# Low parts of nine tables taken from a copy that TensorE makes in PSUM; dense features loaded by dimension; weights split later

## The chip, the cores and the metric

One core of one Trainium2 chip runs the kernel. The metric is the device time of one execution in microseconds (us). TensorE is called PE here, VectorE DVE, ScalarE ACT, GpSimd POOL, and the queue of SyncE, which issues most of the DMAs, SP.

## What is computed

A batch of 2048 samples has 26 sparse features (a row number into a table of 128-wide rows each) and one dense feature vector of 128. The 27 vectors of a sample are multiplied with each other, the 351 products of different vectors go with the dense features through three layers.

```python
e = stack([tbl_f[ids[:, f]] for f in range(26)], axis=1)          # 2048 x 26 x 128
combined = concatenate([dense[:, None, :], e], axis=1)            # 2048 x 27 x 128
inter = einsum('bfd,bgd->bfg', combined, combined)[:, iu, ju]     # 351 pairs
z = concatenate([dense, inter], axis=1)
h = concatenate([z, dense], axis=1)                               # 607 columns
h = maximum(h @ W_top1 + b_top1, 0)                               # 512
h = maximum(h @ W_top2 + b_top2, 0)                               # 256
y = h @ W_top3
```

## The kernel before

**Tiling.** The batch is cut into 8 blocks of 256 samples, each of 2 tiles of 128. `X` holds one block as [dimension, sample, feature]. Two kinds of feature reach it. The 17 features of `GROUPS`, and the dense one (column 0, in group 0), come by tile: POOL issues one indirect DMA for each feature and tile (272 in all, L379) into one of 3 slots of `rows`, SP loads the dense tile into the same slot, PE transposes them by group (`transposes`, L754) and ACT or DVE copies each group to `X` (`group_out`, L286). The nine features of `KEPT`, whose tables are small, are held whole in SBUF: a table has 8 or 10 chunks, DVE (in block 0 for the last two chunks ACT) makes a one-hot mask of 125 x 256 for each chunk, and PE multiplies it with the rounded part `table_hi` and the rest `table_lo` (`select`, L723), 2 matmuls a chunk. The result is copied to `X` by ACT (`select_out`, L444).

**Splitting.** In block 0 a table arrives raw, ACT rounds it (`split_table`, L428), and DVE subtracts the rounded table from the raw one, both from SBUF (`split_table`, L575), once for each table, and then makes that table's masks. The weights of the layers are split in the same way (`split_weights`, L433 and L580); they lie in the room of raw tables, so SP loads them after those tables are split.

**A block.** PE multiplies the pairs of each sample in four units of four quarters (`gram`, L775: 16 small products a quarter). DVE folds these out of PSUM into `pairs` (`fold`, L629), PE transposes `pairs` (`pair_transposes`, L787), and three layers follow (`layer1`, `layer2`, `layer3`). They are computed while PE works on the next block: the order on each engine is written out by hand, and semaphores hold an instruction until what it needs is there. In the last block the dense products of layer 1 (`last_dense`, L836) come after all gram units.

**Order around the change.** In block 0, PE does the selects of nine tables, from the fourth on each followed by one group's transposes of tile 0. ACT's round j there is: round table j+3, `select_out(0, j)`, masks of table j+2, `groups_out(0, j-3)`. Then come the row numbers for two id pairs, the weights, the five groups of tile 1, and the rounded dense block. PSUM has 8 banks; tile 0's groups alternate between banks 7 and 4 (`TR_BANKS`, L75). A select of table j waits for the copy-out of table j-2 (`s_sel_out`).

## Time and profile before

| | |
|---|---|
| median of 3 runs | 376.73 us (375.38 to 379.59) |
| the profiled execution | 375.78 us, its span 374.0 us |
| PE matmul busy | 343.7 us (92%) |
| DVE busy | 302.1 us (81%) |
| ACT busy | 177.6 us (48%) |
| POOL busy | 263.8 us (71%) |

The span runs from the first to the last instruction of the trace; 1.8 us of the profiled execution lie around it. Matmuls are pipelined, so the durations of neighbours overlap and their spacing is shorter than the duration of one. POOL's share is of busy time only; the short pause behind each of its DMAs counts as idle.

### The profile page before, as it was taken

The page shows a single profiled execution, that of the slowest core. Times are in us where ns is not written, and L with a number is a line of the kernel's source. Part 1 is how long each engine was busy: PE and PEld are TensorE (multiplying, and loading weights), DVE is VectorE, ACT ScalarE, POOL GpSimd, SP SyncE. Part 2 cuts the span into 40 slices and gives each one's busy share as a digit, 9 for nine tenths or more (in the row PEclk, how much of TensorE's full clock was granted, in tenths as well). Part 3 has the DMA queues.
Part 4 walks back from the last instruction along what each step waited for, and adds up shares of the span by engine and source line. Part 5 has one row for each costly group of instructions (what it writes and reads, how often), then busy time and mean ns, then how long its engine had stood idle before and what let it go on. Part 6 is the DMA issues. An engine that isn't in the chain of part 4 may idle for free.

```text
span 374.0 us, 14497 instructions
## 1 busy us (share of the span) xinstructions
PE 343.7 (92%) x6276; PEld 312.1 (83%) x6276; DVE 302.1 (81%) x935; ACT 177.6 (48%) x293; POOL 263.8 (71%) x276
## 2 busy tenths in 40 slices
PE   2798869999989999999999999899999999999957
PEld 1797758998789978999789977799789987999746
DVE  1889788997889959998799959899589968994461
ACT  5489882444434542544534542444523543354403
POOL 5888777777777777777777777777777777777200
PEclk9999969999999999999999999999999999999999
DMA  7997653243332433243332433133332332122100
GB/s 160 257 259 195 164 126 80 56 114 85 87 87 58 105 93 90 51 106 94 85 88 59 102 102 83 51 93 93 80 107 57 85 88 80 53 56 53 31 4 0
DMA packets 20391, 34.74 MB, mean 93 GB/s; under 512 B 7651, under 2 KB 10357, under 8 KB 20328
## 3 DMA queue, kind: packets, MB, share of 16 engines
q0 software_dynamic: 8704, 17.84, 21.5%
q1 hardware_dynamic: 11624, 15.98, 14.6%
q8 instruction: 49, 0.80, 0.9%
q14 instruction: 14, 0.11, 0.1%
HBM read 33.79 MB, written 0.01 MB: 90 GB/s over the span
## 4 chain that ended last, share of the span: by engine, by line
PE 76%; SPq 9%; DVE 5%; DMA 3%; ACT 3%; issue 3%; ACTq 0%
PE ps L798 17%; PE ps L744 17%; PE ps L745 15%; PE ps L781 13%; PE ps L766 9%; DVE pairs L641 4%; DMA w1p<-in_b 3%; SPq L332 3%; SPq L313 2%; SPq L338 2%; PE ps L792 2%; PE ps L832 2%; ACT X L387 1%; PE ps L846 1%; DVE pairs L655 1%
## 5 line engine op out<-in xcount | busy, mean ns | idle before, releaser
L379 POOL DMA_INDIRECT rows<-in_tbl,idx x272 | 263.6, 969 | 84.9 <-issue 80.5
L609 DVE TENSOR_SCALAR onehot<-ps 125x256 fp32r<-125x256 f32 x590 | 200.7, 416 | 0.2 <-DVEq L596 0.2
L744 PE MATMUL ps<-onehot,table_hi 125*128 125x256 f32 x608 | 159.4, 298 | 6.0 <-DVE onehot L609 4.2
L745 PE MATMUL ps<-onehot,table_lo 125*128 125x256 f32 x608 | 153.3, 288 | 0.0
L744 PEld LDWEIGHTS ps<-onehot,table_hi 125*128 125x128 f32 x608 | 118.9, 196 | 12.9 <-issue 11.7
L745 PEld LDWEIGHTS ps<-onehot,table_lo 125*128 125x128 f32 x608 | 119.5, 196 | 0.0
L451 ACT COPY X<-ps 128x256 f32<-128x256 f32 x72 | 48.5, 697 | 96.9 <-PE ps L745 64.3
L781 PE MATMUL ps<-X 128*32 128x26 f32 x4096 | 58.6, 195 | 9.0 <-issue 5.9
L781 PEld LDWEIGHTS ps<-X 128*32 128x32 f32 x4096 | 46.3, 111 | 24.3 <-issue 15.2
L570 DVE COPY X<-ps 128x512 f32<-128x512 f32 x28 | 33.5, 1196 | 39.4 <-PE ps L766 39.4
L387 ACT COPY X<-ps 128x384 f32<-128x384 f32 (+1 forms) x52 | 54.6, 1055 | 13.1 <-PE ps L766 12.7
L766 PE MATMUL ps<-ident,rows 128*128 128x128 f32 x288 | 46.1, 283 | 4.9 <-ACT X L387 4.6
L766 PEld LDWEIGHTS ps<-ident,rows 128*128 128x128 f32 x288 | 32.6, 143 | 6.8 <-issue 5.0
L641 DVE STREAM_TRANSPOSE pairs<-ps 128x64 f32<-128x64 f32 x182 | 27.4, 222 | 7.1 <-PE ps L781 6.9
L391 ACT ACTIVATE ps<-ids_i,shift 125x512 f32<-125x512 int32 (+1 forms) x37 | 22.8, 631 | 15.9 <-DVE onehot L609 15.9
L798 PE MATMUL ps<-pairs_T_hi,w1p_hi 123*128 123x256 f32 (+1 forms) x84 | 23.8, 283 | 0.0
L798 PE MATMUL ps<-pairs_T_lo,w1p_hi 123*128 123x256 f32 (+1 forms) x84 | 23.6, 281 | 0.0
L798 PE MATMUL ps<-pairs_T_hi,w1p_lo 123*128 123x256 f32 (+1 forms) x84 | 23.6, 281 | 0.0
L480 ACT ACTIVATE h_hi<-ps 128x256 fp32r<-128x256 f32 x32 | 12.3, 385 | 21.9 <-PE ps L798 18.5
L488 ACT ACTIVATE h<-ps,b_sb 128x256 f32<-128x256 f32 x16 | 7.6, 473 | 27.3 <-PE ps L798 25.0
L798 PE MATMUL ps<-h_hi,w_hi 128*128 128x256 f32 x56 | 19.2, 344 | 0.0
L573 DVE TENSOR_TENSOR table_lo<-raw,table_hi 125x1024 fp32r<-125x1024 f32 (+1 forms) x9 | 11.5, 1282 | 9.4 <-ACT table_hi L431 9.3
(60 smaller groups left out, 296.2 us busy)
## 6 DMA issues: line engine op xcount, KB each, us to landing
ids_i<-in_ids_kept SPq DMA_DIRECT2D x31, 250.0 KB
rows<-in_tbl,idx POOLq DMA_INDIRECT x272
raw<-in_tbl SPq DMA_DIRECT2D x7, 448.0 KB
raw<-in_tbl SPq DMA_DIRECT2D x2, 560.0 KB
rows<-in_dense SPq DMA_DIRECT2D x16, 64.0 KB
w1d<-in_w SPq DMA_DIRECT2D x2, 256.0 KB, 10.5
w_raw<-in_w SPq DMA_DIRECT2D x1, 512.0 KB, 14.1
w1p<-in_w SPq DMA_DIRECT2D x2, 246.0 KB
```

The source lines that it names most:

```text
L379: nc.gpsimd.indirect_dma_start(out=rows[:, t % SLOTS, GATHERED.index(col), :], out_offset=None, in_=tables[col - 1], in_offset=bass.Indire ...
L387: return nc.scalar.copy(dst, src)
L391: return nc.scalar.activation(dst, src, func, bias=shift[0:ROWS_P, at_c:at_c + 1])
L451: nc.scalar.copy(X[:, :, 1 + KEPT[j]], selected(j)).then_inc(s_sel_out, 1)
L570: return nc.vector.tensor_copy(dst, src)
L609: nc.vector.tensor_scalar(onehot[0:ROWS_P, q % RING, :], ps[0:ROWS_P, ID_BANKS[i // 2 % 2], half], float(c), None, ALU.is_equal).then_inc( ...
L641: nc.vector.transpose(pairs[:, :, a:a + 32], src).then_inc(s_fold, 1)
L744: nc.tensor.matmul(selected(j), table_hi[0:ROWS_P, AT[f] + c, :], hot, start=c == 0, stop=False)
L745: nc.tensor.matmul(selected(j), table_lo[0:ROWS_P, AT[f] + c, :], hot, start=False, stop=c == last_c).then_inc(s_used, 1)
L766: last = nc.tensor.transpose(ps[:, TR_BANKS[t % 2][g], j * TILE:(j + 1) * TILE], rows[:, t % SLOTS, GATHERED.index(col), :], ident[:, :])
L781: last = nc.tensor.matmul(ps[32 * s:32 * s + 32, GRAM_BANKS[u], j * COLS:(j + 1) * COLS], X_flat[:, a:a + 32], X[:, b, 0:COLS], start=True ...
L798: last = nc.tensor.matmul(dst, w, x, start=s, stop=e)
```

## The change

- **Tables.** Each table is cut in parts of up to 4 chunks (`PARTS`, 20 in all). PE copies the rounded part to PSUM bank 7 (`copy_part`: one product with a rounded identity), and DVE subtracts from the raw part what lies in PSUM (`split_part`), each part followed by three masks. There is one bank: copy k waits until the subtraction of part k-1 is done. In block 0, PE issues a copy behind each half of a select.
- **Tile 0.** Bank 7 is taken, so the five groups of tile 0 all go through bank 4 (`TR_BANKS_FIRST`).
- **Dense.** The host hands over the dense features transposed. SP loads them by block into `dense_sb` (2 buffers), ACT copies a block to column 0 of `X` (`dense_to_X`) and rounds it from `dense_sb`; group 0 has three features, and PE's dense transposes are gone.
- **Weights.** ACT's `split_weights` stands behind tile 1's groups, DVE's behind the masks of three more tables. SP loads all weights behind one wait.
- **Last block.** The four dense products of layer 1 stand between the gram quarters.

```diff
+SPLIT_CHUNKS = 4
+PARTS = [(i, c, min(c + SPLIT_CHUNKS, CHUNKS[f])) for i, f in enumerate(KEPT) for c in range(0, CHUNKS[f], SPLIT_CHUNKS)]
-GROUPS = [[0, 6, 12, 18], [1, 5, 9, 13], [10, 15, 20], [11, 16, 21, 26], [22, 23, 24]]
+GROUPS = [[6, 12, 18], [1, 5, 9, 13], [10, 15, 20], [11, 16, 21, 26], [22, 23, 24]]
+TR_BANKS_FIRST = [4, 4, 4, 4, 4]
+HI_BANK = 7
...
+        def tr_bank(t, g):
+            return TR_BANKS[t % 2][g] if t else TR_BANKS_FIRST[g]
...
             sp.dma_start(idx[:, 0, :], ids_v[:, 0]).then_inc(s_idx0, 16)
+            sp.dma_start(ident[:, :], identity).then_inc(s_ident, 16)
             sp.dma_start(pick_raw[:, :, :], pick).then_inc(s_pick, 16)
...
-            sp.wait_ge(s_lo, tables_under(w1d_at, 8 * HID1))
+            sp.wait_ge(s_lo, parts_of(tables_under(w1d_at, WEIGHTS_END - w1d_at)))
...
+            def dense_to_X(n):
+
+                act.wait_ge(s_dense[n % 2], 16 * (n // 2 + 1))
+                nc.scalar.copy(X[:, :, 0], dense_sb[:, n % 2, :])
...
+                        if j == 3:
+                            dense_to_X(0)
                         if 3 <= j < 3 + NG:
                             groups_out(0, j - 3)
                     row_numbers(PE_PAIRS)
                     row_numbers(PE_PAIRS + 1)
+                    groups_out(1, 0, 1, 2, 3, 4)
                     split_weights()
-                    groups_out(1, 0, 1, 2, 3, 4)
                     dense_T_out(0)
...
                     h1_out(n - 1, 3, M1_BANKS[3])
                     if not odd:
                         row_numbers(pair + 2)
+                    dense_to_X(n)
+                    dense_T_out(n)
                     groups_out(2 * n, 2)
...
-            def split_table(i):
-                dve.wait_ge(s_hi, i + 1)
-                a, b = AT[KEPT[i]], AT[KEPT[i]] + CHUNKS[KEPT[i]]
-                minus(table_lo[0:ROWS_P, a:b], raw[i][0:ROWS_P], table_hi[0:ROWS_P, a:b]).then_inc(s_lo, 1)
+            def split_part(i, c0, c1):
+
+                dve.wait_ge(s_hi_copy, PARTS.index((i, c0, c1)) + 1)
+                a = AT[KEPT[i]]
+                rounded = ps[0:ROWS_P, HI_BANK, 0:(c1 - c0) * DIM].rearrange("p (c d) -> p c d", d=DIM)
+                nc.vector.tensor_tensor(table_lo[0:ROWS_P, a + c0:a + c1], raw[i][0:ROWS_P, c0:c1], rounded,
+                                        ALU.subtract).then_inc(s_lo, 1)
...
-                if n == 0:
-                    split_weights()
                 masks(n, NS + 1)
                 if n:
+                    dense_T_rest(n)
                     groups_out(2 * n + 1, 1, 3)
                 masks(n, NS + 2)
+                if n == 0:
+                    split_weights()
+                    dense_T_rest(n)
-                dense_T_rest(n)
                 masks(n, NS + 3)
...
+            def copy_part(k):
+
+                i, c0, c1 = PARTS[k]
+                a = AT[KEPT[i]]
+                pe.wait_ge(s_hi, i + 1)
+                if k:
+                    pe.wait_ge(s_lo, k)
+                nc.tensor.matmul(ps[0:ROWS_P, HI_BANK, 0:(c1 - c0) * DIM], ident_r[0:ROWS_P, 0:ROWS_P],
+                                 table_hi[0:ROWS_P, a + c0:a + c1].rearrange("p c d -> p (c d)"),
+                                 start=True, stop=True).then_inc(s_hi_copy, 1)
...
             pe.wait_ge(s_pick_r, 1)
             pe.wait_ge(s_first_r, 1)
-            for k in range(2):
-                first_row_numbers(k)
+            first_row_numbers(0)
+            pe.wait_ge(s_ident_r, 1)
+            copy_part(0)
+            first_row_numbers(1)
+            copy_part(1)
+            copy_part(2)
+            copied = 3
...
                     for j in range(NS):
-                        select(0, j)
+                        for half in range(2):
+
+                            while copied < parts_of(j + 1):
+                                copy_part(copied)
+                                copied += 1
+                            select(0, j, half, 2)
+                            if copied < len(PARTS):
+                                copy_part(copied)
+                                copied += 1
...
                 transposes(t + 1, 2)
+                if not more:
+                    last_dense(n, 0)
                 gram(n, 1, 2)
...
+                else:
+                    last_dense(n, 3)
                 gram(n, 2, 2)
...
                 for q in range(4):
                     gram(n, 3, q)
             last = BLOCKS - 1
-            last_dense(last, 0, M1)
             pair_transposes(last)
```

**Where instructions stand.** A row gives the line, the operation, output and inputs with shape, a count where it repeats, and the semaphores it waits for. At the program's start PE does this before:

```order
L718 MATMUL ps<-first_r,pick_r 125x256 [waits s_first_r,s_pick_r]
L718 MATMUL ps<-first_r,pick_r 125x256 x7
L744 MATMUL ps<-onehot,table_hi 128x256 [waits s_hot,s_lo]
L745 MATMUL ps<-onehot,table_lo 128x256
L744 MATMUL ps<-onehot,table_hi 128x256
```

And this after the change (L751 is `copy_part`, L776 and L777 are the select):

```order
L739 MATMUL ps<-first_r,pick_r 125x256 [waits s_first_r,s_pick_r]
L739 MATMUL ps<-first_r,pick_r 125x256 x3
L751 MATMUL ps<-table_hi,ident_r 125x512 [waits s_hi,s_ident_r]
L739 MATMUL ps<-first_r,pick_r 125x256 x4
L751 MATMUL ps<-table_hi,ident_r 125x512 [waits s_lo,s_hi] x2
L776 MATMUL ps<-onehot,table_hi 128x256 [waits s_hot,s_lo]
```

Three copies stand ahead of the first select, and the third is of the second table.

At the end of the selects of block 0, PE goes from the eighth table to the ninth, before:

```order
L744 MATMUL ps<-onehot,table_hi 128x256
L745 MATMUL ps<-onehot,table_lo 128x256
L766 MATMUL ps<-ident,rows 128x128 [waits s_tr_act,s_rows0_4]
L766 MATMUL ps<-ident,rows 128x128 x2
L744 MATMUL ps<-onehot,table_hi 128x256 [waits s_hot,s_sel_out,s_lo]
```

And after (L795 are the transposes of a group):

```order
L776 MATMUL ps<-onehot,table_hi 128x256
L777 MATMUL ps<-onehot,table_lo 128x256
L751 MATMUL ps<-table_hi,ident_r 125x512 [waits s_lo,s_hi]
L795 MATMUL ps<-ident,rows 128x128 [waits s_tr_act,s_rows0_4]
L795 MATMUL ps<-ident,rows 128x128 x2
L751 MATMUL ps<-table_hi,ident_r 125x256 [waits s_lo,s_hi]
L776 MATMUL ps<-onehot,table_hi 128x256 [waits s_hot,s_sel_out,s_lo]
```

A copy stands on either side of the group's transposes, which now wait for the copy-out of the group just before them.

On ACT, behind the last select's copy-out of block 0, before:

```order
L451 COPY X<-ps 128x256 [waits s_used]
L391 ACTIVATE ps<-ids_i,shift 125x512 [waits s_hot,s_ids1]
L391 ACTIVATE ps<-ids_i,shift 125x512 [waits s_hot,s_ids0]
L438 CAST w1p_hi<-w1p 123x512 [waits s_w,s_lo]
L438 CAST w1p_hi<-w1p 123x512
L438 CAST w1p_hi<-w1p 106x512
L440 CAST w1s_hi<-w1d 128x512 [waits s_w_sum]
L442 CAST w_hi<-w_raw 128x1024 [waits s_w2]
L387 COPY X<-ps 128x4x128 [waits s_tr] x2
```

And after (L397 is a group's copy-out, L448 to L452 are the weights):

```order
L401 ACTIVATE ps<-ids_i,shift 125x512 [waits s_hot,s_ids0]
L397 COPY X<-ps 128x3x128 [waits s_tr]
L397 COPY X<-ps 128x4x128 [waits s_tr]
L397 COPY X<-ps 128x3x128 [waits s_tr]
L397 COPY X<-ps 128x4x128 [waits s_tr]
L397 COPY X<-ps 128x3x128 [waits s_tr]
L448 CAST w1p_hi<-w1p 123x512 [waits s_w,s_lo]
L448 CAST w1p_hi<-w1p 123x512
L448 CAST w1p_hi<-w1p 106x512
L450 CAST w1s_hi<-w1d 128x512 [waits s_w_sum]
L452 CAST w_hi<-w_raw 128x1024 [waits s_w2]
L477 CAST dense_T_hi<-dense_sb 128x256
```

The five groups of tile 1 now stand ahead of the weights.

## Rows read from the trace of the kernel before

**Rows 1.** Windows: us, busy of PE, PEld, DVE, ACT, POOL, clock, DMA share, GB/s

```profile
50.00:60.00 10.00, 8.47 (x162) 7.30 (x162) 9.66 (x27) 6.61 (x8) 7.76 (x8) 0.66 0.31 85
107.00:149.00 42.00, 41.25 (x791) 37.64 (x781) 36.51 (x114) 18.72 (x31) 31.64 (x35) 1.00 0.34 85
```

**Rows 2.** Waits: who waited for whom, us in total, times, longest

```profile
POOL rows L379 <- issue: 80.5, 264, 0.3
PE ps L766 <- ACT X L387: 4.6, 5, 2.6
```

**Rows 3.** Chain that ended last: start, us, what

```profile
34.29 12.82 DMA w1p<-in_b
...
68.67 0.92 PE ps L792 x6
71.50 1.42 PE ps L798 x12
...
324.31 0.92 PE ps L792 x6
...
356.24 2.15 issue
```

**Rows 4.** One line, POOL's gathers: durations in ns, min, median, max

```profile
L379 POOL DMA_INDIRECT rows<-in_tbl,idx x272: 940/944/1974, 2.8 to 348.0; - x136
```

**Rows 5.** Timeline of POOL: start us, us, what, idle before and releaser

```profile
12.89 1.46 POOL L379 DMA_INDIRECT rows<-in_tbl,idx  x1 [0.30 <-issue]
...
37.74 1.25 POOL L379 DMA_INDIRECT rows<-in_tbl,idx  x1 [0.30 <-issue]
...
348.01 0.94 POOL L379 DMA_INDIRECT rows<-in_tbl,idx  x1 [0.30 <-issue]
```

**Rows 6.** Timeline of DVE, block 0 and the start of block 3

```profile
12.30 1.23 DVE L573 TENSOR_TENSOR table_lo<-raw,table_hi 125x1024 fp32r<-125x1024 f32 x1 [1.15 <-ACT table_hi L431]
...
38.09 5.39 DVE L609 TENSOR_SCALAR onehot<-ps 125x256 fp32r<-125x256 f32 x16
...
...
64.65 3.96 DVE L641 STREAM_TRANSPOSE pairs<-ps 128x64 f32<-128x64 f32 x26 [0.94 <-PE ps L781]
...
154.58 1.09 DVE L573 TENSOR_TENSOR pairs_T_lo<-ps,pairs_T_hi 123x256 fp32r<-123x256 f32 x3
```

**Rows 7.** Timeline of ACT in block 0

```profile
11.22 1.04 ACT L431 CAST table_hi<-raw 125x1024 fp32r<-125x1024 f32 x1 [1.92 <-DMA raw<-in_tbl]
...
20.23 0.67 ACT L451 COPY X<-ps 128x256 f32<-128x256 f32 x1 [2.60 <-PE ps L745]
...
30.36 1.17 ACT L387 COPY X<-ps 128x512 f32<-128x512 f32 x1
...
38.30 0.94 ACT L387 COPY X<-ps 128x384 f32<-128x384 f32 x1
...
43.14 0.74 ACT L451 COPY X<-ps 128x256 f32<-128x256 f32 x1
...
47.18 1.66 ACT L438 CAST w1p_hi<-w1p 123x512 fp32r<-123x512 f32 x3 [2.21 <-DMA w1p<-in_b]
```

**Rows 8.** Timeline of PE: block 0, and the last group of the last tile

```profile
5.05 2.04 PE L718 MATMUL ps<-first_r,pick_r 11*125 11x256 f32 x8 [5.05 <-ACT first_r L500]
10.63 0.55 PE L744 MATMUL ps<-onehot,table_hi 125*128 125x256 f32 x1 [3.54 <-DVE onehot L609]
...
35.65 0.63 PE L766 MATMUL ps<-ident,rows 128*128 128x128 f32 x4 [0.25 <-ACT X L387]
...
43.93 2.08 PE L781 MATMUL ps<-X 128*32 128x26 f32 x128 [1.36 <-ACT X L451]
...
51.53 0.88 PE L766 MATMUL ps<-ident,rows 128*128 128x128 f32 x3 [2.63 <-ACT X L387]
...
57.08 0.52 PE L781 MATMUL ps<-X 128*32 128x26 f32 x32
...
352.29 0.55 PE L766 MATMUL ps<-ident,rows 128*128 128x128 f32 x3
```

More of the change, by code:

```diff
@@ L31 @@
 NL = len(GATHERED)
-assert sorted(GATHERED + [1 + f for f in KEPT]) == list(range(FEATS))
+assert sorted([0] + GATHERED + [1 + f for f in KEPT]) == list(range(FEATS))
 GROUPS_DVE = [1, 3]
@@ L90, with dlrm_kernel @@
     FOLDS += [f for f in (COLS - 1 - i, SPLIT - 1 - i) if f >= (SPLIT if f == COLS - 1 - i else 0)]
-def dlrm_kernel(nc, dense, ids, ids_kept, tables, w1, b1, w2, b2, w3, identity, pick, shifts, out):
+def dlrm_kernel(nc, dense_T, ids, ids_kept, tables, w1, b1, w2, b2, w3, identity, pick, shifts, out):
     fp32, f32r, i32 = mybir.dt.float32, mybir.dt.float32r, mybir.dt.int32
@@ L198, in dlrm_kernel @@
         s_rows = [[sem(f"s_rows{t}_{g}") for g in range(NG)] for t in range(SLOTS)]
-        s_dense = [sem(f"s_dense{t}") for t in range(SLOTS)]
+        s_dense = [sem(f"s_dense{b}") for b in range(2)]
         s_ids = [sem(f"s_ids{b}") for b in range(ID_BUFS)]
@@ L250, in chunk_number, with parts_of @@
             return (i // NS) * ALL_CHUNKS + AT[KEPT[i % NS]] + c
+        def parts_of(n):
+            return sum(i < n for i, _, _ in PARTS)
+        def tr_bank(t, g):
+            return TR_BANKS[t % 2][g] if t else TR_BANKS_FIRST[g]
         def hot_number(i, c):
@@ L672, in _ @@
                     for j in range(NS):
-                        split_table(j)
-                        masks(0, j)
+                        parts = [part for part in PARTS if part[0] == j]
+                        for k, part in enumerate(parts):
+                            split_part(*part)
+                            masks(0, j, 3 * k, 3 * k + 3)
                 else:
@@ L754, in transposes @@
             def transposes(t, g):
-                if g == 0:
-                    pe.wait_ge(s_dense[t % SLOTS], 16 * (t // SLOTS + 1))
                 if t % 2 == 0 and t and g < 2:
                     pe.wait_ge(s_h1_lo, M1 * (t // 2 - 1) + g + 1)
-                count = sum(1 for col in GROUPS[g] if col)
-                pe.wait_ge(s_rows[t % SLOTS][g], 16 * count * (t // SLOTS + 1))
-                same_bank = [h for h in range(g) if TR_BANKS[t % 2][h] == TR_BANKS[t % 2][g]]
+                pe.wait_ge(s_rows[t % SLOTS][g], 16 * len(GROUPS[g]) * (t // SLOTS + 1))
+                same_bank = [h for h in range(g) if tr_bank(t, h) == tr_bank(t, g)]
                 if same_bank:
@@ L834, in layer3, with last_dense @@
                 last.then_inc(s_m3, 1)
[L836 removed]
+            def last_dense(n, m):
                 pe.wait_ge(s_dT_lo, n + 1)
[L838 to L841 removed]
+                cols = slice(m * P, (m + 1) * P)
+                products(ps[:, LAST_M1_BANKS[m], 0:BLOCK], w1s_hi[:, cols], w1s_lo[:, cols],
+                         dense_T_hi[:, :], dense_T_lo[:, :], True, False)
             def last_layer1(n):
@@ L925, in _ @@
                 transposes(t + 1, 2)
+                if not more:
+                    last_dense(n, 0)
                 gram(n, 1, 2)
                 transposes(t + 1, 3)
+                if not more:
+                    last_dense(n, 1)
                 gram(n, 1, 3)
@@ L944, in _ @@
                 gram(n, 2, 3)
+                if not more:
+                    pe.wait_ge(s_y, n)
+                    last_dense(n, 2)
                 for q in range(4):
@@ L985 @@
     dlrm_kernel(
-        nc, dram("dense", inputs["r_dense_features"]), dram("ids", ids),
+        nc, dram("dense_T", _np.asarray(inputs["r_dense_features"]).T), dram("ids", ids),
         dram("ids_kept", ids[:, KEPT].reshape(BLOCKS, BLOCK, NS).transpose(0, 2, 1).reshape(-1)), [dram(n, inputs[n]) for n in _TABLES],
```

77 lines of the change are left out of this document (32 added, 45 removed).

## Prediction

> **What bounds the kernel now.** I read the windows first. In a block of the middle PE is busy 41.25 of 42.00 us, DVE 36.51, ACT 18.72 [rows 1]: PE has hardly a gap there, and what delays PE once is not made good later. The chain of waits shows the same beat: PE's transposes of the folded pairs start at 68.67 for block 0 and at 324.31 for block 6, 42.6 us a block [rows 3].
>
> The reader may take POOL for a second bound. It issues 272 gathers, 0.94 us each with 0.30 us between, from 2.8 to 348.0 us without a real wait; the last starts at 348.01 and ends at 348.95, and PE transposes the last group at 352.29 [rows 2, 4, 5, 8]. POOL is thus some 3 us ahead of PE, and the waits name no DMA of rows for which PE stood; PE's transposes waited 4.6 us in all, for ACT's copies [rows 2]. POOL is close, but PE is behind.
>
> Block 0 is different: there PE waits for ACT and DVE. DVE starts the second table at 12.30, and ACT copies tables and groups out without a pause from 20.23 to 43.14; then the first gram unit starts at 43.93 [rows 6 to 8]. Two things follow. The weights land only at 47.1 (34.29 + 12.82) and ACT stands in front of them for 2.21 us, so tile 1's third group waits 2.63 us and starts at 51.53 [rows 3, 7, 8]. In 50 to 60 us the granted clock is 0.66 on average, a stretch at the lower of its two levels; PE had been idle in part before it [rows 1, 8]. Unit 2 starts at 57.08, the folds at 64.65 [rows 6, 8].
>
> **Prices.** At the full clock 12 matmuls of 256 columns take 1.42 us, 0.118 each, and 8 of them 0.95; at the lower level, at which PE starts, 8 take 2.04 with the tail of the last, 0.23 each at most [rows 3, 8]; I take 0.21. A copy of 512 columns is not in the trace: by columns it is 0.24 to 0.46, and DVE can begin some 0.15 later. A mask takes 5.39/16 = 0.337. A subtraction from PSUM of 256 columns takes 1.09/3 = 0.36, one from SBUF of 1024 columns 1.23 [rows 6]; 512 columns from PSUM lie between 0.6 (half of 1.23) and 0.72 (twice 0.36), and I take 0.6. DVE's work on the tables then grows by 1 us only; the waits count for more.
>
> **The start.** SP issues the identity ahead of the first loads and twice the dense bytes, some 0.3 us. The second table is rounded at 11.22 to 12.26 [rows 7], now to 12.5. Copy 2 is of that table and stands ahead of the first select, so this starts at 13.0, not 10.63 [rows 8]. The selects of tables 0 and 1 are 32 matmuls (6.8 at 0.21), with three copies (1.3) and the row numbers (0.9) among them: 22.0, or 21.4 if the clock rises on the way. ACT's first copy-out moves from 20.23 to 21.4: +1.15.
>
> **Tile 0 through one bank.** From there ACT has no pause, so its later work moves with it: +1.15, +0.45 for `dense_to_X`, -0.25 because group 0 has three features (0.94 against 1.17) [rows 7]. Group 0's copy-out starts at 30.36 and group 2's at 38.30, so a round is 3.97. Now they start at 32.0 (+1.6), 35.7 and 39.65. PE's transposes of group g wait for the copy-out of group g-1; before, only that of g-2 had to be out, and one wait of 0.25 was left [rows 8]. DVE starts table 3 at 21.6 and needs 3.2 a table (two parts 1.2, six masks 2.0), so it ends table 5's second part, for which the copy ahead of group 1 waits, at 30.2; PE is ready at 30.5 and stands until 32.9; for group 2 until 36.9, for group 3 until 40.6. Behind PE stand the copies, and behind these DVE: its table parts come 2.0, 0.7 and 1.5 us late.
>
> From group 3 on I walk the chain. Transposes to 41.15; half a select of table 7 (10 matmuls, 1.2) to 42.35; copy 17, ready at 42.7; part to 43.3; masks (1.0) to 44.3; part 18 to 44.9; masks to 45.9; part 19 (256 columns, 0.35) to 46.25. The select of table 8 needs all three parts and has 20 matmuls: 46.3 to 48.7. Its copy-out takes 0.74, and gram starts at 49.6, not at 43.93: +5.7.
>
> **What the weights give back.** The groups of tile 1 no longer wait for the weights. Gram unit 0 takes 2.1, the five groups with the four quarters of unit 1 some 5.2 (bounded by the copy-outs between them): unit 2 at 56.9, against 57.08. The remaining 7.6 us (57.08 to 64.65) bring PE to 64.4. But DVE is later. Its masks of table 8 end at 46.9, those of the next three tables (24, 8.1 us, and 0.3 for an id) at 55.3. ACT reaches the weights only when tile 1 is out, at 56.85, and needs 3.2 (1.66 for three of five casts [rows 7], the rest by size): 59.8. DVE's last subtraction (1.23), two memsets, the dense rest: 62.15; sixteen masks (5.39): 67.55. The folds, 3.96 us, start there and not at 64.65: **+2.9 us**, and PE's pair transposes at 71.6. The DMA of the weights is hidden (it lands some 9 us ahead); without that cover the old 2.2 us come back.
>
> **Blocks 1 to 7.** Two dense transposes fewer a block, 0.12 each, on PE, the bound: -0.24 x 7 = **-1.7**. `dense_to_X` and the earlier rounding add 0.85 us to ACT between a copy-out of h1 and group 2; ACT is idle over half the block [rows 1] and I cost them at nothing; without that cover they would be 0.85 a block on the group behind it.
>
> **The end.** The dense products, 12 matmuls or 1.4 us, lay under the last folds. Now they stand ahead of them, in the stretch in which PE stood 2.15 us with nothing named [rows 3]. If that pause takes them in they cost 0, if not 1.4; I take +0.3, as quarter gaps and pause together are longer than they are. A gain is at most the 2.15.
>
> **Sum.** 2.9 - 1.7 + 0.3 = +1.5. The profiled execution took 375.78 (span 374.0), which gives 377.3; it was 0.95 below the median of the runs, so I say **378.2** beside 376.73. About 1% is what a measurement of this kernel tells from no change.
>
> **POOL and the port.** The trace shows what the new subtraction is good for. Eight gathers that start while DVE subtracts a table from SBUF take longer than 0.94: the first 1.46, the last 1.25, the longest 1.97 [rows 4, 5]; the extra is 5.2 us together. With one operand in PSUM these should be 0.94, and POOL should end at 343.7. I credit nothing for it, since PE needs its last rows at 352 or later.
>
> The Trainium skill, SBUF — State Buffer, section Practical consequences, says that a VectorE instruction with two SBUF inputs contends with a GpSimd instruction that reads SBUF; this case's gathers of up to 1.97 us agree. The same section infers that tensor_tensor leaves descriptor generation alone, which would give POOL nothing here (last gather still at 348.95 against my 343.7). The rows speak against that inference, and my sum is the same by either.
>
> **Rivals.**
> - *The single bank costs nothing.* If PE and DVE are not held by ACT's copy-outs, gram starts at 45.3 (only ACT's +1.35), the folds at 63.3 (18.0 later, as above): -1.4 - 1.7 + 0.3 = -2.8, 374.0. For it: only one wait of 0.25 in the same place before. Against it: two groups of distance then, one now. 0.20.
> - *The clock drops again.* With folds at 67.55 and PE through its selects at about 68.2, PE idles 3.4 us. Before, a stretch at half the clock lay in 50 to 60 us: 0.66 granted in 10 us is 6.8 us of it, 3.4 us lost where PE bounds. Part lies under the wait: +2.6, 380.8. For it: the one drop of the run came behind idle time; against it: through the blocks of the middle the clock stays at 1.00 [rows 1]. 0.25.
> - *POOL paces after all* (the other side). If PE's unnamed pauses are waits for rows, the 5.2 us come off the end: 371.5. It decides if PE stands for rows at the last group; for it, 3 us of distance through 340; against it, no such wait is listed. 0.12.
> - My forecast: 0.40, between 376 and 380.5. Rest 0.03.
>
> **How the numbers follow.** The terms are unsure by 1.5 (gram start), 1.1 (end) and 0.7 (blocks). The range goes from the single bank at nothing (374.0) to the dropped clock with 1.1 at the end (382). Faster by over 1% (below 373) is POOL and a little of the first rival, 0.15; slower by over 1% (over 380.5) is most of the clock case and the upper end of mine, 0.30; the rest, 0.55, is within 1%.
>
> **What would show it.** First select at 13.0; transposes of tile 0 waiting for ACT three times, 1 to 2.4 us each; gram at 49.6; folds at 67.5 right behind DVE's masks, with PE idle ahead of the pair transposes; the block beat 42.4; POOL's last gather ending near 343.7 and all gathers over tables at 0.94. I am wrong if the folds start at or before 64.7, if PE names rows as what it waits for, or if the last gram unit ends more than 5.5 us ahead of the pair transposes.

## The result, and the profile after the change

| | before | after |
|---|---|---|
| median of the runs | 376.73 us (375.38 to 379.59) | 380.88 us (380.13 to 381.96) |
| the profiled execution | 375.78, span 374.0 | 380.63, span 378.8 |
| PE, DVE, ACT, POOL busy | 343.7, 302.1, 177.6, 263.8 us | 347.3, 301.7, 175.1, 257.9 us |

The ratio after to before is 1.0107, with a 95% interval of 1.0064 to 1.0149. Beside other kernels on another chip it came out as 1.0086 (1.0050 to 1.0122). The change makes this kernel slower by about 1%; I had said 378.2, and no change that can be told as the likeliest.

I follow the time by four marks. The folds of block 0 start at 68.44 (before 64.65). The timeline of PE in the changed kernel gives the rest (start us, us, what, idle before and releaser):

```profile
32.77 0.63 PE L795 MATMUL ps<-ident,rows 128*128 128x128 f32 x4 [1.80 <-ACT X L397]
...
36.75 0.52 PE L795 MATMUL ps<-ident,rows 128*128 128x128 f32 x3
...
40.46 0.63 PE L795 MATMUL ps<-ident,rows 128*128 128x128 f32 x4 [0.78 <-ACT X L397]
...
49.61 1.89 PE L810 MATMUL ps<-X 128*32 128x26 f32 x128 [0.75 <-ACT X L460]
...
55.97 0.38 PE L810 MATMUL ps<-X 128*32 128x26 f32 x20 [0.76 <-issue]
...
72.43 1.05 PE L821 MATMUL ps<-ident,pairs 128*123 128x128 f32 x6 [3.51 <-DVE pairs L661]
115.61 0.92 PE L821 MATMUL ps<-ident,pairs 128*123 128x128 f32 x6
...
327.09 0.92 PE L821 MATMUL ps<-ident,pairs 128*123 128x128 f32 x6 [0.33 <-DVE pairs L661]
...
361.34 0.76 PE L810 MATMUL ps<-X 128*32 128x26 f32 x66 [0.66 <-issue]
365.69 1.64 PE L821 MATMUL ps<-ident,pairs 128*123 128x128 f32 x6 [3.58 <-DVE pairs L675]
```

Against [rows 3] the pair transposes are 3.76 us later in block 0, 2.78 in block 6, and 3.14 in the last block (365.69; before, 362.55); the span ends 4.8 later. So block 0 costs 3.8, blocks 1 to 6 give 1.0 back, the last block takes 0.4 more, and another 1.7 us are lost behind the last pair transposes. The first gram unit is at 49.61 where [rows 8] has 43.93.

The timeline of DVE shows how the 5.7 us at the gram become 3.8 at the folds; it answers to [rows 6]:

```profile
46.06 3.40 DVE L629 TENSOR_SCALAR onehot<-ps 125x256 fp32r<-125x256 f32 x10
50.08 5.39 DVE L629 TENSOR_SCALAR onehot<-ps 125x256 fp32r<-125x256 f32 x16 [0.62 <-ACT ps L401]
55.39 0.68 DVE L602 TENSOR_TENSOR w1d<-w1d 128x512 f32<-128x512 f32 x1
58.26 1.90 DVE L590 TENSOR_TENSOR w1p_lo<-w1p,w1p_hi 123x512 fp32r<-123x512 f32 x3 [2.19 <-ACT w1p_hi L448]
...
63.14 5.39 DVE L629 TENSOR_SCALAR onehot<-ps 125x256 fp32r<-125x256 f32 x16
68.44 3.94 DVE L661 STREAM_TRANSPOSE pairs<-ps 128x64 f32<-128x64 f32 x26
```

DVE works from 46.06 on with two pauses only: 0.62 us for row numbers from ACT, and 2.19 us in which it waits for ACT's first rounded weight. The folds begin as soon as its masks are done, with no wait, and PE stands 3.51 us for them. In the kernel before it stood 0.25 there:

```profile
68.67 0.92 PE L792 MATMUL ps<-ident,pairs 128*123 128x128 f32 x6 [0.25 <-DVE pairs L641]
```

The windows, in the columns of [rows 1], show the clock:

```profile
50.00:60.00 10.00, 8.87 (x332) 7.25 (x322) 7.73 (x20) 7.87 (x12) 7.63 (x8) 1.00 0.52 108
107.00:149.00 42.00, 41.34 (x784) 37.75 (x783) 36.48 (x115) 19.25 (x34) 31.90 (x34) 1.00 0.35 87
...
362.00:364.00 2.00, 0.10 (x12) 0.00 (x0) 1.85 (x15) 0.00 (x0) 0.00 (x0) 0.80 0.04 8
366.00:368.00 2.00, 2.00 (x11) 2.00 (x11) 1.08 (x3) 1.12 (x3) 0.00 (x0) 0.50 0.00 0
368.00:370.00 2.00, 2.00 (x11) 2.00 (x11) 0.19 (x1) 0.00 (x0) 0.00 (x0) 0.50 0.00 0
70.00:80.00 10.00, 7.57 (x51) 7.57 (x52) 9.80 (x39) 2.59 (x6) 7.56 (x9) 0.83 0.20 55
```

The low stretch of [rows 1] in 50 to 60 us is gone (0.66 is now 1.00), but two new ones go with the two waits of 3.5 us: 0.83 on average in 70 to 80, and 0.50, the lower of the two levels, in 366 to 370. The second begins while PE still waits (0.80 in 362 to 364). The pair transposes of the last block took 1.64 us there and 0.92 in block 6.

POOL did what was forecast. Its gathers, from the view of its one line, against [rows 4]:

```profile
L389 POOL DMA_INDIRECT rows<-in_tbl,idx x272: 940/944/1502, 2.6 to 342.8; - x136
```

The last one starts at 342.8 and not at 348.0, and no gather beside a table's subtraction is longer than 0.95 (the two long ones, 1.19 and 1.50, lie beside the weights). The time of the kernel got nothing from it.

### The profile page after: what moved, and what is told of

It is laid out like the page before. It is cut to its first block, busy times and chain, and to the rows that moved or that the text cites. A ratio compares the mean times of both kernels' runs of the same rounds, so it can differ in the third digit from the quotient of the medians.

```text
span 378.8 us, 14525 instructions
## 1 busy us (share of the span) xinstructions
PE 347.3 (92%) x6280; PEld 313.2 (83%) x6280; DVE 301.7 (80%) x946; ACT 175.1 (46%) x302; POOL 257.9 (68%) x276
## 4 chain that ended last, share of the span: by engine, by line
PE 73%; DVE 6%; issue 2%; ACT 2%
PE ps L827 18%; PE ps L776 16%; PE ps L777 14%; PE ps L810 12%; PE ps L795 7%; DVE pairs L661 4%; PE ps L821 2%; PE ps L861 2%; PE ps L874 1%; DVE onehot L629 1%; ACT X L397 1%; DVE pairs L675 1%; PE ps L890 1%; ACT ps L401 1%; ACT h L500 0%
## 5 line engine op out<-in xcount | busy, mean ns | idle before, releaser
L389 POOL DMA_INDIRECT rows<-in_tbl,idx x272 | 257.7, 947 | 85.7 <-issue 80.5
L776 PE MATMUL ps<-onehot,table_hi 125*128 125x256 f32 x608 | 158.0, 296 | 1.1 <-DVE table_lo L597 0.9
L777 PE MATMUL ps<-onehot,table_lo 125*128 125x256 f32 x608 | 151.9, 286 | 1.3 <-issue 1.3
L776 PEld LDWEIGHTS ps<-onehot,table_hi 125*128 125x128 f32 x608 | 117.7, 194 | 7.2 <-issue 4.6
L777 PEld LDWEIGHTS ps<-onehot,table_lo 125*128 125x128 f32 x608 | 118.0, 194 | 0.5
L397 ACT COPY X<-ps 128x384 f32<-128x384 f32 (+1 forms) x52 | 50.2, 971 | 15.9 <-PE ps L795 15.5
L795 PE MATMUL ps<-ident,rows 128*128 128x128 f32 x272 | 43.4, 278 | 4.7 <-ACT X L397 3.8
L795 PEld LDWEIGHTS ps<-ident,rows 128*128 128x128 f32 x272 | 30.2, 140 | 7.2 <-issue 6.1
L597 DVE TENSOR_TENSOR table_lo<-raw,ps 125x512 fp32r<-125x512 f32 (+1 forms) x20 | 13.1, 657 | 13.9 <-PE ps L751 13.8
```

Source lines behind the costliest of these rows:

```text
L389: nc.gpsimd.indirect_dma_start(out=rows[:, t % SLOTS, GATHERED.index(col), :], out_offset=None, in_=tables[col - 1], in_offset=bass.Indire ...
L397: return nc.scalar.copy(dst, src)
L776: nc.tensor.matmul(selected(j), table_hi[0:ROWS_P, AT[f] + c, :], hot, start=c == 0, stop=False)
L777: nc.tensor.matmul(selected(j), table_lo[0:ROWS_P, AT[f] + c, :], hot, start=False, stop=c == last_c).then_inc(s_used, 1)
L795: last = nc.tensor.transpose(ps[:, tr_bank(t, g), j * TILE:(j + 1) * TILE], rows[:, t % SLOTS, GATHERED.index(col), :], ident[:, :])
```

## The experiments

The change has three parts that can be made alone: the tables, the place of the weights, and the dense input (with the last dense products). The first four runs took the change apart in the coarse way and tried its end, the next four separated the weights from the dense part, and the last four tested the clock. Ratios are to the kernel before, run beside them on the same chip. The columns in the middle are starts of the folds of block 0, of the pair transposes of blocks 0, 6 and 7, and the span, in each profiled execution:

| run | folds | pairs 0 | pairs 6 | pairs 7 | span | median | ratio (95%) |
|---|---|---|---|---|---|---|---|
| before | 64.65 | 68.67 | 324.31 | 362.55 | 374.0 | 376.73 | |
| after | 68.44 | 72.43 | 327.09 | 365.69 | 378.8 | 380.88 | 1.0107 (1.0064, 1.0149) |
| tables_only | 66.41 | 70.39 | 326.27 | 363.93 | 376.9 | 378.19 | 1.0022 (0.9998, 1.0046) |
| old_tables | 66.94 | 70.92 | 325.07 | 363.88 | 377.4 | 378.42 | 1.0020 (0.9995, 1.0044) |
| dense_last | 67.98 | 71.97 | 327.24 | 367.24 | 380.6 | 381.01 | 1.0100 (1.0053, 1.0148) |
| filler | 68.37 | 72.36 | 327.32 | 365.36 | 378.0 | 380.33 | 1.0103 (1.0051, 1.0155) |
| weights_early | 66.56 | 70.56 | 326.27 | 366.15 | 380.1 | 378.54 | 0.9997 (0.9970, 1.0024) |
| weights_late | 67.25 | 71.80 | 326.78 | 365.25 | 376.6 | 380.30 | 1.0071 (1.0040, 1.0103) |
| dense_alone | 65.26 | 69.26 | 322.97 | 362.51 | 375.6 | 377.28 | 0.9967 (0.9935, 0.9998) |
| groups_first | 68.94 | 72.93 | 327.61 | 366.03 | 378.7 | 379.35 | 1.0039 (1.0004, 1.0074) |
| after_again | 67.80 | 71.79 | 327.63 | 366.70 | 380.2 | 381.99 | 1.0086 (1.0050, 1.0122) |
| fill_both | 68.44 | 72.43 | 327.35 | 365.56 | 377.0 | 378.77 | 1.0019 (0.9989, 1.0050) |
| dense_fill_end | 65.36 | 69.36 | 323.41 | 362.51 | 373.9 | 375.91 | 0.9954 (0.9928, 0.9981) |

Between two executions of one kernel a mark moves by 0.7 us (after and after_again), so I read folds to 0.7 and ratios by their intervals.

### The tables part alone

The kernel before with `PARTS`, `copy_part`, `split_part` and all groups of tile 0 through bank 4; dense input, weights and last dense products as before. Its core:

```diff
-                        select(0, j)
+                        for half in range(2):
...
+                            select(0, j, half, 2)
...
-                        split_table(j)
-                        masks(0, j)
+                        parts = [part for part in PARTS if part[0] == j]
+                        for k, part in enumerate(parts):
+                            split_part(*part)
+                            masks(0, j, 3 * k, 3 * k + 3)
```

> The kernel before with the tables part alone: copies by TensorE through PSUM bank 7, parts and masks in turns, tile 0 through bank 4, identity loaded early. Dense, weights and last block are as before. Theory (the copies stand behind transposes that wait for ScalarE, and the weights give part of it back): the first gram unit starts near 49 us, not 43.9; the weights then stand ahead of tile 1's groups for 3.2 us though they have landed, so unit 2 starts near 60.7 and the folds near 68.3 instead of 64.65: 380 to 381 us against 376.7. Rival (GpSimd paces, so freeing its port shortens the kernel): the last gather ends 5 us earlier and the time is 371 to 373.

Folds at 66.41, +1.8 and not +3.7, and a time that is at most 0.5% above the kernel before. The gram starts as late as in the whole change (49.00), but two thirds of that are taken up again behind it, since DVE meets ACT's weights at once:

```profile
50.61 1.94 DVE L590 TENSOR_TENSOR w1p_lo<-w1p,w1p_hi 123x512 fp32r<-123x512 f32 x3 [1.16 <-issue]
```

The folds wait for nothing here: DVE's own work sets them, where before it was PE [rows 6].

So my theory, that the single bank and the copies make the whole loss of block 0, was wrong in size. The rival that POOL would bring the time down fell too: the gathers were at 0.95 us (mean 948 ns), and the time did not go under the kernel before.

### All but the tables

The changed kernel with the tables part undone:

```diff
-TR_BANKS_FIRST = [4, 4, 4, 4, 4]
+TR_BANKS_FIRST = TR_BANKS[0]
...
-                        parts = [part for part in PARTS if part[0] == j]
-                        for k, part in enumerate(parts):
-                            split_part(*part)
-                            masks(0, j, 3 * k, 3 * k + 3)
+                        split_table(j)
+                        masks(0, j)
```

> The changed kernel with the tables part alone undone: VectorE subtracts whole tables from SBUF, tile 0 through banks 7 and 4. Dense by dimension, weights late and the last block as in the change. Theory: gram starts near 44.4, folds near 62.4 (18.0 later), 2.3 us ahead of before; blocks 1 to 7 give 1.1 to 1.7, the last block takes 0.4 and, if its idle 3.6 us ahead of the pair transposes lower the clock again, 1.7 more: 375 to 376. TensorE then reaches the last group near 349 us, where GpSimd's last rows land, so a wait for rows of up to 1 us may appear for the first time. Rival (the tables part is not what costs): 380 to 382.

A plain miss: the folds came at 66.94, later than in the kernel before, though gram starts at 42.88. The part that I had taken for a gain, the later weights, costs something by itself. DVE's timeline:

```profile
56.76 1.90 DVE L589 TENSOR_TENSOR w1p_lo<-w1p,w1p_hi 123x512 fp32r<-123x512 f32 x3 [7.42 <-ACT w1p_hi L447]
```

With all of tile 1 ahead of the weights on ACT, DVE stands 7.4 us. PE ran at the lower level for most of 44 to 58 us in this profile, so this run alone does not part the order from the clock. It gave the new theory (A): the place of the weights is what makes block 0 late.

### The weights alone, undone and done

weights_early is the changed kernel with the weights back at their old place (and loaded behind three waits of SP); weights_late is the opposite edit of ACT's and DVE's order on the kernel before.

```diff
-                    groups_out(1, 0, 1, 2, 3, 4)
                     split_weights()
+                    groups_out(1, 0, 1, 2, 3, 4)
...
+                if n == 0:
+                    split_weights()
                 masks(n, NS + 1)
...
                 if n == 0:
-                    split_weights()
                     dense_T_rest(n)
```

> The changed kernel with one part undone: the weights are split where they were before (ScalarE ahead of tile 1's groups, VectorE ahead of the masks behind the ninth table), loaded behind three waits. The two single parts run so far moved the folds of block 0 to 66.4 (tables alone) and 66.9 (all but the tables), against 64.65 before and 68.4 with all. Theory A, the place of the weights is the bad part of the second group: VectorE waits there for ScalarE's first weight for at most 1.2 us instead of 2.2, folds of block 0 at 66.5 to 67, pair transposes 70.5 to 71, later blocks gain 0.24 each: 378.5 to 379.3. Theory B, the masks of the ninth table and the copies ahead of them set the end of block 0 alone and the weights don't matter: folds at 68.2 or later, 380.5 to 381. Rival C, the weights in front of tile 1's groups hold TensorE by 2 us as they did before and the clock falls again in 50 to 60: folds at 68 to 69, TensorE names ScalarE's copy-outs for over 2 us at the third group, 380 to 381.5.

> The kernel before with one part done alone: the weights are split later, on ScalarE behind tile 1's groups and on VectorE behind the masks of three more tables. Theory A: VectorE has its masks done at 48.7 and stands until ScalarE has copied the last group of tile 1 out, as in the run without the tables part (7.4 us of waiting for the first weight): folds of block 0 at 66.5 to 67.5 against 64.65, and nothing gives it back: 379 to 380. Theory B: TensorE no longer waits 2.6 us for the third group, the clock stays high and the folds start by 64.7: 375.5 to 377.5. If the rows of tile 1's last groups are late, TensorE names the gathers there, 1 to 3 us.

Both came out as theory A had them. Undone, the folds start at 66.56 and the time is that of the kernel before (0.9997). Done alone, they start at 67.25, and the kernel is 0.7% slower (380.30, 0.3 above the range I had given). weights_late has the loads of the kernel before and its granted clock in 50 to 60 us (0.66), so neither the loads nor the clock there make its folds late. DVE of weights_early, and then DVE and PE of weights_late:

```profile
51.02 1.95 DVE L592 TENSOR_TENSOR w1p_lo<-w1p,w1p_hi 123x512 fp32r<-123x512 f32 x3 [1.14 <-issue]
...
66.56 3.94 DVE L663 STREAM_TRANSPOSE pairs<-ps 128x64 f32<-128x64 f32 x26
```

```profile
56.84 1.90 DVE L573 TENSOR_TENSOR w1p_lo<-w1p,w1p_hi 123x512 fp32r<-123x512 f32 x3 [6.80 <-ACT w1p_hi L438]
...
67.25 3.93 DVE L641 STREAM_TRANSPOSE pairs<-ps 128x64 f32<-128x64 f32 x26
```

```profile
51.87 0.66 PE L766 MATMUL ps<-ident,rows 128*128 128x128 f32 x4 [2.38 <-DMA rows<-in_tbl,idx]
...
54.52 0.90 PE L766 MATMUL ps<-ident,rows 128*128 128x128 f32 x3 [1.61 <-DMA rows<-in_tbl,idx]
```

The last two lines are the wait for rows that the kernel before did not have. Once PE no longer stands for ACT's copies at tile 1's third group, it stands for POOL's gathers at the last two, 4.0 us together. In the changed kernel this wait is gone: POOL's gathers are shorter there and PE comes later (gram at 49.61, here at 43.59); no run separates the two. DVE's wait is 2.19 there in place of 6.80, but not because the weights come sooner: they come at 58.26 and not at 56.84. DVE itself gets there 6.0 us later, held by the tables part. So the two parts overlap: alone they cost 1.8 and 2.6 us at the folds, together 3.8.

### The dense part alone

The kernel before with the dense input by block and dimension, and with `last_dense` between the gram quarters:

```diff
-GROUPS = [[0, 6, 12, 18], [1, 5, 9, 13], [10, 15, 20], [11, 16, 21, 26], [22, 23, 24]]
+GROUPS = [[6, 12, 18], [1, 5, 9, 13], [10, 15, 20], [11, 16, 21, 26], [22, 23, 24]]
...
+                    dense_to_X(n)
+                    dense_T_out(n)
```

> The kernel before with the dense part and the place of the last dense products alone; tables and weights as before. Theory A: block 0 keeps its folds at 64.4 to 65 (the dense block costs ScalarE 0.45 us ahead of group 0 and takes 0.25 from it), blocks 1 to 7 gain 0.24 each, so the pair transposes of block 6 start at 322.5 to 323.2 instead of 324.3, and the time is 375.5 to 377, at or a little under the kernel before. Rival: the row loads or the clock in block 0 take it back as in the run without the tables part (folds after 66.5): 378 to 379.

As expected up to the last block: folds 65.26, pair transposes of block 6 at 322.97, 1.3 us ahead of the kernel before. The ratio is 0.9967, so this part is a small gain or nothing. But the gain of 1.3 us at block 6 had shrunk to nothing at the last block (362.51 against 362.55), and behind it the span is 13.1 us where the kernel before has 11.4. In the grams of the last block PE paused for 1.90 us, though the dense products stand between the quarters:

```profile
358.42 0.50 PE L807 MATMUL ps<-X 128*32 128x26 f32 x35 [1.90 <-issue]
```

### ACT's order in tile 0

The changed kernel; ACT copies the group out first in each of its rounds:

```diff
+                        if 3 <= j < 3 + NG:
+                            groups_out(0, j - 3)
                         if j + 2 < NS:
                             last_masks(j + 2)
                         if j == 3:
                             dense_to_X(0)
-                        if 3 <= j < 3 + NG:
-                            groups_out(0, j - 3)
```

> The changed kernel with ScalarE's order in tile 0 turned round: in each round it copies the group out ahead of the masks it makes there (and ahead of the dense copy in the first). Only ScalarE's two last rounds have such masks, so most of the gain can come at group 0, by the 0.45 us of the dense copy, and at groups 3 and 4. Theory A, the single bank holds TensorE and the copies behind it: each of the three waits for copy-outs falls, the ninth table's last mask and the first gram come 0.5 to 1.4 us earlier, folds 67.0 to 68.0, 379.7 to 380.6. Theory B, VectorE alone sets it (its table parts and masks, then 2.2 us for the weights): gram earlier by at most 0.3 us, folds at 68.3 to 68.6, no change against 380.9.

PE starts the last table's select 1.3 us earlier (44.89 against 46.20), but the gram only at 49.79, no earlier than in the changed kernel. The windows show why; here 40 to 50 us:

```profile
40.00:50.00 10.00, 7.66 (x69) 6.94 (x71) 6.92 (x19) 5.31 (x10) 7.56 (x9) 0.83 0.37 112
```

The granted clock is 0.83 there, and the select ran at the lower level. So this profile can't tell what the order alone is worth; its folds (68.94) are outside what theory A had. The runs are at 1.0039, under the two ratios of the changed kernel by 0.5 to 0.7%, in favour of theory A by more than it had asked for; the intervals overlap. That the order helps is not shown.

### The end: the last dense products, and the clock

dense_last is the changed kernel with the twelve products behind all grams again:

```diff
-                if not more:
-                    last_dense(n, 0)
...
+            pe.wait_ge(s_y, last)
+            for m in range(M1):
+                last_dense(last, m)
             pair_transposes(last)
```

> The changed kernel with the dense products of the last block put back behind all gram units (as before). Theory: they fill 1.4 us of TensorE's idle time under the last folds, idle falls from 3.6 to about 2 us, and the clock stays at its upper level there: 1.7 us for the clock and 0.4 for the products ahead of the folds, 378.8 against 380.9. Rival (the clock falls there for another reason, as at a fixed place in time): only 0.4 of it, 380.5.

filler is the changed kernel with 12 products, which nobody reads, ahead of the last pair transposes:

```diff
+            for m in range(M1):
+                cols = slice(m * P, (m + 1) * P)
+                for w, x in ((w1s_hi, dense_T_hi), (w1s_lo, dense_T_hi), (w1s_hi, dense_T_lo)):
+                    nc.tensor.matmul(ps[:, 0, BLOCK:2 * BLOCK], w[:, cols], x[:, :], start=False, stop=False)
             pair_transposes(last)
```

> The changed kernel with 12 more products of 256 columns behind the last gram unit; they go to half a bank that nothing reads, and the outputs are unchanged. TensorE does 1.4 us more work. Theory (idle time there lowers the clock): faster than the change by about 1.7 us, 379.2, with the granted clock at 1.00 through the last layers. Rival (the place of the dense products matters by their 0.4 us alone): 380.9 or a little more.

Neither brought the time down beyond its interval: 381.01 and 380.33, where I had expected 378.8 and 379.2. In dense_last a pause without a name came within the last grams, and the clock fell behind it:

```profile
362.69 0.96 PE L810 MATMUL ps<-X 128*32 128x26 f32 x53 [2.71 <-issue]
363.58 0.58 PE L827 MATMUL ps<-dense_T_hi,w1s_hi 128*128 128x256 f32 x1
363.96 0.42 PE L827 MATMUL ps<-dense_T_hi,w1s_lo 128*128 128x256 f32 x1
```

It is the same kind of pause as the 2.15 in [rows 3], behind which the clock stayed at 1.00. In the filler run 12 products left PE idle for 1.97 us, and the clock still fell (0.66 in 365 to 370). So 12 products were too few, or the theory was wrong; the last runs were made to settle this with more of them. fill_both is the changed kernel with such products (`w1s_hi` by `dense_T_hi`, 128x256) in both idle stretches, 26 in bank 2 and 28 in bank 0:

```diff
+                    if n == 1:
...
+                        filler(2, 26, True)
                     pair_transposes(n - 1)
...
+            filler(0, 28, False)
             pair_transposes(last)
```

> The changed kernel as it is, beside the others on one chip. Both theories: folds of block 0 near 68.4, TensorE idle 3.5 us ahead of the pair transposes of block 0 and of the last block, a stretch at the lower clock behind each: 380 to 381, 0.8 to 1.1% over the kernel before.

> The changed kernel with products whose results nobody reads in TensorE's two idle stretches of 3.5 us: 26 ahead of the pair transposes of block 0 and 28 ahead of those of the last block (0.12 us each, up to 3.3 us; outputs are the same). Theory, the idle stretch is what the clock falls after, and the fall in the last block costs 1.3 to 2 us behind the pair transposes: both stretches at the lower clock vanish (granted clock 1.00 in 70 to 80 and in 362 to 370), pair transposes of the last block take 0.92 us and not 1.64, the time is 378.3 to 379.3. Rival, the fall comes from the whole load over a longer time and not from the idle stretch: the clock still falls at 362 to 370, 380 to 381.5.

The time (378.77) and both stretches came out as the theory had them; the changed kernel itself came to 381.99, 1.0 above its range. PE of fill_both, at block 0 and at the last block:

```profile
68.74 3.20 PE L836 MATMUL ps<-dense_T_hi,w1s_hi 128*128 128x256 f32 x26
72.43 0.92 PE L821 MATMUL ps<-ident,pairs 128*123 128x128 f32 x6 [0.49 <-DVE pairs L661]
...
361.91 3.57 PE L836 MATMUL ps<-dense_T_hi,w1s_hi 128*128 128x256 f32 x28
365.56 0.92 PE L821 MATMUL ps<-ident,pairs 128*123 128x128 f32 x6
```

The windows of fill_both, and then of after_again:

```profile
70.00:80.00 10.00, 9.51 (x81) 9.30 (x80) 9.96 (x40) 3.27 (x7) 7.56 (x9) 1.00 0.27 63
366.00:368.00 2.00, 1.97 (x17) 1.77 (x16) 1.09 (x3) 0.92 (x3) 0.00 (x0) 1.00 0.03 8
```

```profile
70.00:80.00 10.00, 8.21 (x57) 8.21 (x58) 9.65 (x36) 3.36 (x7) 7.56 (x9) 0.83 0.24 61
366.00:368.00 2.00, 1.29 (x7) 1.30 (x7) 0.69 (x5) 0.42 (x2) 0.00 (x0) 0.50 0.00 0
```

PE was given 54 useless products (6.8 us of them) and the kernel became 3.2 us faster, 378.77 against 381.99. Filling an idle stretch also raises the load, so the run shows that the fall depends on what PE does there, and does not single out the idle time. The pair transposes of block 0 stand at the same 72.43 as in the changed kernel. From there to those of block 1 it takes 41.82 us and not 43.18 (weights_early, which has no fall there either, takes 41.81): the fall in block 1 costs 1.4 us there. Behind the last pair transposes the span is 11.4 us as before and not 13.1 to 13.5: the fall there costs 1.7 to 2.1.

Only the second gain can be followed to the end. In fill_both PE stood for a copy-out of ACT one block later, and the clock fell there:

```profile
153.42 0.36 PE L776 MATMUL ps<-onehot,table_hi 125*128 125x256 f32 x1 [1.53 <-ACT X L460]
152.00:158.00 6.00, 4.58 (x26) 4.62 (x27) 4.88 (x29) 1.85 (x3) 4.72 (x5) 0.72 0.22 57
```

From the pair transposes of block 1 to those of block 2 it took 44.56 us, against 41.70 in the changed kernel, and at block 6 fill_both is no longer ahead (327.35 against 327.09). So of the 3.2 us between fill_both and after_again 2.1 lie behind the last pair transposes; what filling block 0 is worth in the end is not shown.

The Trainium skill, TensorE: Matmul & The Clock Gate, Part 1: The HAM clock gate, says that the clock of an idle array is halved until the array has been busy again. The granted clock here agrees: 0.50 at the end of the idle stretch of 3.58 us and behind it, 1.00 where it was filled.

dense_fill_end is dense_alone with 28 such products ahead of the last pair transposes, which is the only edit shown here. dense_last_old is dense_alone with the twelve last dense products behind all grams, by the edit of dense_last.

```diff
+            filler(0, 28, False)
             pair_transposes(last)
```

> The run with the dense part alone, with 28 products whose results nobody reads ahead of the last pair transposes, so that TensorE is not idle for 3.6 us there. Theory: the clock stays high in the tail and the span behind the last pair transposes is 11.4 us as before and not 13.1, so 375.4 to 376.3 against 377.3 for the dense part alone. Rival, the clock falls anyway: 377 to 377.8.

> The kernel before with the dense input by dimension alone: tables, weights and the place of the last dense products as before. Theory: the twelve products keep TensorE busy under the last folds (idle 2 us there and not 3.6), the clock stays high in the tail as in the kernel before, and the grams of the last block end at the same distance: 375.2 to 376.2, 0.3 to 0.5% under the dense part with the new place. Rival, the place of these products makes no difference, since the pause of 2 us within the last grams comes in either: 377 to 377.6.

dense_fill_end is 0.5% faster than the kernel before: 375.91, 0.9954 (0.9928 to 0.9981). In the profiles its span is 1.7 us shorter than that of dense_alone, with the last pair transposes at the same 362.51 in both, so this difference lies in the tail, where one has the fall and the other has not. The ratios of the two, 0.9954 and 0.9967, differ by 0.5 us only and their intervals overlap, so the runs do not confirm the 1.7. dense_last_old is inconclusive and outside what either theory had: 378.57, a ratio of 0.9970 with an interval from 0.9931 to 1.0010.

## Why the prediction was right and where it was wrong

**The result lies in the range (374 to 382), but the likeliest case was not the one that came.** What came is the rival called *The clock drops again*, to which I gave 0.25 and the time 380.8. Its mechanism was right: PE idle for 3.4 us ahead of the pair transposes of block 0 (3.51), then a stretch at half the clock. Its price was 2.6 us at that place; the fall in block 1 measured 1.4, and a second one, which no case of mine had, 1.7 to 2.1 in the tail. That its 380.8 stands beside the measured 380.88 is luck: a fall priced too high made up for one left out and for 0.9 us of block 0.

**The start and tile 0: right in time.** First select at 13.07 (13.0), first gram at 49.61 (49.6). Of the three waits for ACT's copy-outs only two came, 1.80 and 0.78, and the copy ahead of the ninth table's select waited 0.70 for DVE, the select 0.88. The rival *The single bank costs nothing* falls: with the tables part alone the gram starts at 49.00 and the folds are 1.8 us late.

**What the weights give back: the step that failed.** I wrote that the groups of tile 1 no longer wait for the weights, and set that against the late gram. It is true for PE, and the low clock in 50 to 60 us did go. But at that point DVE is what sets the folds, and it now waits for weights that stand behind PE's and ACT's work on tile 1. I computed the folds in that order (67.55; they came at 68.44, since a pause of 0.76 in the grams made ACT 0.7 late, and since my sum is short by 0.25: 56.85 and 3.2 make 60.05, not 59.8), but never asked where they would be with the weights left in place. The runs say 66.56: of the 3.8 us of block 0 the tables make 1.8 and the weights, with the tables in, 1.9 (2.6 alone). The time says the same: with the weights back in place it is that of the kernel before, 0.9997. The dense part makes 0.15 with the tables (66.56 against 66.41) and 0.6 alone, within what one profile can tell.

**Blocks 1 to 7: right in kind.** I had -1.7 for seven blocks. Blocks 1 to 6 gave 1.0 back in the profile; less the 1.4 us of the clock in block 1 that would be 2.3, but fill_both, without that fall and with another, gave 0.7. dense_alone gained 1.3 from start to block 6 against a loss of 0.6 at its pair transposes in block 0: 1.9. Pauses of 1 to 2 us in the grams, different in each execution, lie in these numbers. ACT's added work stayed hidden.

**The end: the term was right, what follows it was not.** To the last pair transposes the last block took 0.36 more (I had 0.3), and the pause in the grams fell from 2.15 to 0.66, as I had hoped. That both fit so well is partly luck: from the pair transposes of block 6 to those of block 7 the runs with these products between the quarters took 38.0 (filler) to 39.9 us (weights_early), and their pauses were 0.56 to 1.90. What I did not see: the twelve products had been what PE did under DVE's last folds. The timeline of PE in the kernel before has, at its last pair transposes:

```profile
362.55 0.92 PE L792 MATMUL ps<-ident,pairs 128*123 128x128 f32 x6 [1.96 <-DVE pairs L655]
```

Without the products PE idles 3.58 us there in place of 1.96, and the last layer starts at half the clock. I had asked what the products cost ahead of the folds, and not what their absence costs behind.

**POOL: right.** Last gather ending at 343.8 (343.7), though the change adds a wait for the last copy, which I had not counted and for which POOL stood 1.21 us; no gain from it: the rival *POOL paces after all* falls with tables_only at 1.0022. The Trainium skill, SBUF — State Buffer, section Practical consequences, says that a VectorE instruction with two SBUF inputs contends with a GpSimd instruction that reads SBUF. The trace agrees: with one operand in PSUM the gathers beside it took 0.94 to 0.95 us, not up to 1.97. By the inference of that section which the prediction set beside its sum, the last gather would have stayed at 348.95; the measured 343.8 decides against it.

**Sum.** In the profiled executions 3.8 - 1.0 + 0.4 + 1.7 = 4.8 against my 1.5. The difference is 0.9 in block 0, 1.4 and 1.7 for the clock, less 0.7 that the blocks gave beyond my term. The split of the blocks into 1.4 and 0.7 is that of one profile.

## What to carry to other kernels

Work moved out from under a wait is not free when it was free there: ask what the engine does in its place, and what the granted clock did where it stood idle; here a fall with 3.5 us of idle time on PE cost 1.4 us in its block and 1.7 to 2.1 at the end of the program. Products that nobody reads bought back what was lost at the end; in the middle the gain was lost again one block later, in the one profile that has it. When a producer (ACT) is moved behind another engine's chain, walk its consumer (DVE) too, and compare with the variant that leaves it in place: the same part can take 2.6 us off one wait and add 7 to another.

## What I had not expected of the hardware

- **The granted clock falls at different places in executions that are alike.** An idle stretch of 3.5 to 3.6 us was followed by a low stretch in each of the profiles that has one. One of 2.0 us was followed by none in the kernel before and in weights_late, but by one in tables_only and in the filler run. In groups_first the clock fell at 45 us, in old_tables it averaged 0.66 from 40 to 60. In the blocks of the middle it fell behind pauses of 1.53 (fill_both, 153.42), 1.61 (tables_only, 193.85) and 1.65 us (weights_early, 194.04), and these blocks took 44.6 to 44.7 us; behind 1.65 us in after_again (196.50) it did not.
- **PE pauses for 0.6 to 2.7 us within the grams of the last block, with nothing named.** In dense_last the windows of 1 us have PE, DVE, ACT and POOL at 0, and a transfer of 16 GB/s at the start of it, at a time when no load of data is left:

```profile
360.00:361.00 1.00, 0.00 (x0) 0.00 (x0) 0.00 (x0) 0.00 (x0) 0.00 (x0) 1.00 0.06 16
361.00:362.00 1.00, 0.00 (x0) 0.00 (x0) 0.00 (x0) 0.00 (x0) 0.00 (x0) 0.95 0.00 0
```

  The view of the DMA queues for 353 to 364 us of this run lists it as code:

```profile
q8 instruction: 3, 0.05, 1.9%
```

  256 small products in a row use up instructions quickly, and PE may be waiting for the next piece of the program. With the dense products between the quarters the pause was 0.56 to 1.90 in nine profiles, and with them behind all grams 1.88 to 2.74 in five. This is argued from the coincidence; no run took it apart.
